# Graph network, second layer: a third picked group of edges a turn, partly on VectorE, and a new form of the one-hot compare

## Chip, cores, metric

The kernel runs on one core of a Trainium2 chip. The metric is the device time of one execution in microseconds, the median of several runs. Shorter is better.

## What is computed

Two layers on a graph of N = 6250 nodes (128 numbers each) and E = 200,000 edges, sorted by destination. Layer 0 is an attention convolution and is not touched. Layer 1, which the change is about, is

```python
e_in = concatenate([x[src], x[dst]], axis=-1)
edge_new = relu(e_in @ We1 + be1) @ We2 + be2
agg = segment_sum(edge_new, dst, num_segments=N)
mesh_new = mlp(concatenate([x, agg], axis=-1), Wn1, bn1, Wn2, bn2)
return x + mesh_new        # and a layer norm around it
```

## The kernel before

Before layer 1's edge loop two tables stand in device memory: `p_table` = x times the upper half of We1, `r_table` = x times the lower half, plus be1. An edge's hidden row is then relu(p_table[src] + r_table[dst]). Since the edges are sorted by destination, a chunk of 1024 edges touches a window of at most W = 80 destinations. There are 196 chunks. They run in 28 turns (`TURNS`) of seven (`SLOTS`), and each of the seven positions u has its own buffers.

A chunk has eight groups of 128 edges. For each group GpSimd (POOL in the profile) issues one indirect DMA (L1744, in `gather`) that fetches 128 rows of `p_table` into `msg[u]`. Chunks at the two positions in `PICKED` = (5, 1) have a *picked* group: the first 128 edges are not gathered. ScalarE (ACT) copies their 128 source columns, one column at a time, from `x1T` (x transposed, in SBUF; the profile calls it hT, whose memory it uses) into `picked[g]` (L1622, in `pick_columns`), in batches of eight: one load of eight indices into registers, then eight copies of 128x1. TensorE multiplies the picked columns by We1 (L1766).

For each chunk:

- SyncE (SP) loads windows and indices up to seven chunks ahead (`load_window`, `load_src_ahead`, `load_picks_ahead`).
- VectorE (DVE) `hots` builds the two one-hot matrices of the next chunk: `in_win` (L1873), `hot` (L1876) and its transpose `hotT` (L1885, for a picked group also L1883).
- TensorE (PE) `edges` multiplies hotT by the window's rows of r_table (L1762). DVE `boths` adds that to the gathered rows, after a wait for the gathers to land (L1899, for a picked group a copy, L1897). ACT `relus` (L1822). PE `sums` multiplies by hot (L1777), ACT `copy_sums` (L1830), PE `turn_back` transposes (L1784, L1785), DVE `add` adds to `acc` (L1909).

Each engine runs a list of these steps written by hand. DVE before: hots(c+1), boths(c), add(c-2). PE before: sums(c-1), turn_back(c-2), edges(c+1). ACT before: picks, copy_sums(c-2), relus(c). POOL waits only for the indices and for `sums` of seven chunks ago. From turn 14 on the node part of finished blocks runs along (`moments`, `normal` with L1570 on DVE).

In `hots` the operands are placed with care: `p_iota` and `p_node` (the window's node numbers, along the row and down the column) lie in PSUM, and hotT is a `scalar_tensor_tensor` of an SBUF tensor, read with a step of 8 or 7 elements, with `p_node` from PSUM:

```python
e.scalar_tensor_tensor(out=hotT_of(c)[:, j0:J, :], in0=dst_row[u][:, j0 * P:CH].rearrange(row_j, j=J - j0),
    scalar=start_b[0:W, bass.ds(number(c), 1)], in1=p_node..., op0=ALU.subtract, op1=ALU.is_equal)
```

Of the kernel before, what the change touches and what calls it, by code (L numbers as in the profile page):

```python
# [16 lines left out]
J = 8  # L17
# [6 lines left out]
PICKED = (5, 1)  # L24
BATCH = 8
BY_ACT = P // BATCH
# [15 lines left out]
def gnn_kernel(nc, x, src, dst, edge_attr, edge_weight, node_vec, time_w, time_b, Wx, bx, Wq, bq, Wk, bk,  # L42
# [28 lines left out]
    with ExitStack() as whole:  # L71
# [1356 lines left out]
        with ExitStack() as ctx:  # L1428
# [15 lines left out]
            node_sq = sb("node_sq", [W, W], ctx=ctx)  # L1444
            in_win = sb("in_win1", [P, J], ctx=ctx)
# [20 lines left out]
            p_nodes = ctx.enter_context(nc.psum_tensor("p_iota", [P, W + 1], F32))  # L1466
            p_iota, p_node = p_nodes[:, 0:W], p_nodes[0:W, W:W + 1]
# [7 lines left out]
            picked_act = sem("picked_act")  # L1475

            def pick_number(g, turn):

                return turn * len(PICKED) + (g - 1) % len(PICKED)
# [98 lines left out]
            def layer1_round(r):  # L1578
# [3 lines left out]
                with ExitStack() as c2:  # L1582
# [6 lines left out]
                    def group_of(c):  # L1589

                        return PICKED.index(c[1]) if at_first and c[1] in PICKED else None

                    def rows_before(c):

                        return gathered_before(c) if group_of(c) is None else c[0] * (16 * (J - 1))

                    def rows_after(c):

                        return gathered(c) if group_of(c) is None else c[0] * (16 * (J - 1)) + 16 * (J - 1)

                    def loaded_by(c):

                        extra = 16 if c[1] in PICKED else 0
                        if at_first:
                            return (c[0] + 1) * (48 + extra)
                        return (c[0] + base) * 48 + 48 + TURNS * extra

                    def pick_columns(e, engine, copy, done, g, turn, first, n, of):

                        if first == 0:  # L1610
                            e.wait_ge(picks_in[g], val(e, turn * 16 + 16))
                            e.sem_inc(passed, 1)
                            if not isinstance(turn, int) or turn > 0:
                                e.wait_ge(edge_full[0], val(e, turn * SLOTS + (PICKED[g] - SLOTS + 1)))
                                e.sem_inc(passed, 1)
                        for b in range(first, first + n):
                            at = b * BATCH
                            _, nodes = nc.values_load_multi_w_load_instructions(  # L1618
                                picks_i[g][0:1, at:at + BATCH], engines=(engine,), min_val=0, max_val=N - 1,
                                skip_runtime_bounds_check_because="the source of an edge is the number of a node")  # L1620
                            for k in range(BATCH):
                                op = copy(picked[g][:, at + k:at + k + 1], x1T[:, bass.ds(nodes[k], 1)])  # L1622
                        if first + n == of:
                            op.then_inc(done, 1)

                    def pick_step(e, engine, copy, done, c, of):

                        per = -(-len(PICKED) * of // SLOTS)
                        at, end = c[1] * per, min((c[1] + 1) * per, len(PICKED) * of)
                        while at < end:  # L1630
                            g = at // of
                            n = min(end, (g + 1) * of) - at
                            turn = c[0] if g == 0 else c[0] + 1
                            if not (isinstance(turn, int) and turn == TURNS):
                                pick_columns(e, engine, copy, done, g, turn, at - g * of, n, of)
                            at += n

                    def pick_first(e, engine, copy, done, of):
                        pick_columns(e, engine, copy, done, 1, 0, 0, of, of)

                    @block.sync
                    def _(e):
# [14 lines left out]
                        def load_picks(g, turn):  # L1657

                            if not isinstance(turn, int) or turn > 0:
                                before = val(e, pick_number(g, turn) - len(PICKED) + 1)  # L1660
                                e.wait_ge(picked_act, before)
                                e.sem_inc(passed, 1)
                            at = val(e, (turn * SLOTS + PICKED[g]) * CH)
                            e.dma_start(picks_i[g][:, :], row(src[bass.ds(at, P)])).then_inc(picks_in[g], 16)

                        def load_picks_ahead(c):

                            i, u = c
                            if u == 2 and not (isinstance(i, int) and i == 0):
                                load_picks(0, i)  # L1670
                            elif u == 5 and not (isinstance(i, int) and i == TURNS - 1):
                                load_picks(1, i + 1)
# [40 lines left out]
                        if at_first:  # L1713
                            for g in (1, 0):
                                load_picks(g, 0)
# [35 lines left out]
                    def _(e):  # L1751
                        def edges(c):
# [5 lines left out]
                            for h in range(2):  # L1758
                                again(e, both_done[h], n0)
                                g = group_of(c) if h == 0 else None  # L1760
                                for j in range(4 * h, 4 * h + 4):
                                    mm = e.matmul(p_edge[h][:, j % 4, :], hotT_of(c)[:, j, :], r_win[u][:, :], start=True, stop=(j > 0 or g is None))  # L1762
                                    if j == 0 and g is not None:
                                        ready = val(e, pick_number(g, c[0]) + 1)
                                        e.wait_ge(picked_act, ready)
                                        mm = e.matmul(p_edge[0][:, 0, :], picked[g][:, :], we1[:, 0, :], start=False, stop=True)  # L1766
                                mm.then_inc(edge_full[h], 1)
# [19 lines left out]
                        def step(c):  # L1787
                            if not is_first(c):
                                sums(shift(c, -1))
                            if not is_first(c) and not is_first(shift(c, -1)):  # L1790
                                turn_back(shift(c, -2))
                            if not is_last(c):
                                edges(shift(c, 1))

# [13 lines left out]
                        sums((TURNS - 1, SLOTS - 1))  # L1808
                        turn_back((TURNS - 1, SLOTS - 2))
# [6 lines left out]
                    def _(e):  # L1816
# [15 lines left out]
                        def step(c):  # L1832
                            if at_first:
                                pick_step(e, mybir.EngineType.Activation, e.copy, picked_act, c, BY_ACT)
                            if not is_first(c) and not is_first(shift(c, -1)):
                                copy_sums(shift(c, -2))
                            relus(c)

                        def step_grouped(c, k):
                            if c[1] == 4:  # L1840
                                relu_hidden(e, k)
                            elif c[1] == 6:
                                roots(e, k)
                            step(c)

                        if at_first:
                            e.sem_inc(hid_done, 1)
                            pick_first(e, mybir.EngineType.Activation, e.copy, picked_act, BY_ACT)
# [3 lines left out]
                        copy_sums((TURNS - 1, SLOTS - 2))  # L1852
# [6 lines left out]
                    def _(e):  # L1859
                        def hots(c):  # L1860
# [21 lines left out]
                            if j0:  # L1882
                                e.scalar_tensor_tensor(out=hotT_of(c)[:, 0, :], in0=dst_row[u][:, 0:P], scalar=start_b[0:W, bass.ds(number(c), 1)],  # L1883
                                                       in1=p_node.broadcast_to([W, P]), op0=ALU.subtract, op1=ALU.is_equal)
                            e.scalar_tensor_tensor(out=hotT_of(c)[:, j0:J, :], in0=dst_row[u][:, j0 * P:CH].rearrange(row_j, j=J - j0),  # L1885
                                                   scalar=start_b[0:W, bass.ds(number(c), 1)], in1=p_node.unsqueeze(2).broadcast_to([W, J - j0, P]),
                                                   op0=ALU.subtract, op1=ALU.is_equal).then_inc(hotT_done, 1)
# [23 lines left out]
                        def step(c):  # L1911
                            if not is_last(c):
                                hots(shift(c, 1))
                            boths(c)
                            if not is_first(c) and not is_first(shift(c, -1)):
                                add(shift(c, -2))

                        if at_first:
# [3 lines left out]
                            e.tensor_reduce(p_node, node_sq[:, :], AX_X, ALU.add).then_inc(fixed, 1)  # L1922
# [11 lines left out]

                        hots((0, 0))
                        if at_first:
                            e.sem_inc(y_done, 1)
# [81 lines left out]
```

## Time and profile before

| | before |
|---|---|
| median of 3 runs | 4092.7 us (4091.31 to 4093.76) |
| the profiled execution | 4090.99 us |
| its span in the profile | 4088.8 us |
| busy: PE, DVE, ACT, POOL | 2902.8, 2493.5, 2497.4, 2964.7 us |

The span is the time between the first and the last instruction of the trace, and the execution's own time is 2.2 us more. A busy time is a sum of an engine's instructions. For POOL the time between two gathers counts as idle, put down to "issue", which means that it waited for nothing that the trace shows.

### The profile page before, as it was taken

To read this page: it belongs to the slowest core of one execution; us is meant where nothing else is said; L and a number is where in the kernel's file an instruction comes from. 1 tells how busy PE (TensorE), PEld (TensorE's weight loads), DVE (VectorE), ACT (ScalarE), POOL (GpSimd) and SP (SyncE) were. 2 spreads that over 40 slices of the span, in tenths; PEclk is the share of its full clock that TensorE was granted. 3 is DMA by queue.
4 is the path that set the end of the run, shared out by engine and by line. 5 is a ranking of instruction groups with operands and counts; after the bars stand their busy time and mean duration, and the time that the engine had idled before them with its cause. 6 is when DMAs were issued, how large, how long until landed. Compare 5 with 4: busy or idle time off the path is not lost. (4 is left out here: it accounts for less than half of the span.)

```text
span 4088.8 us, 90253 instructions
## 1 busy us (share of the span) xinstructions
PE 2902.8 (71%) x18890; PEld 2648.6 (65%) x18891; DVE 2493.5 (61%) x5568; ACT 2497.4 (61%) x10068; POOL 2964.7 (73%) x3137
## 2 busy tenths in 40 slices
PE   6888888888888788888865565655556565666656
PEld 4877777777777777777744555555556555555656
DVE  4877777777777777777765444444444555555544
ACT  3767777777777677777646555455555555555553
POOL 5777777777777777777536777777777777777775
PEclk8999999999999999999987777767767777777777
DMA  6333333333333333333234333333333333333332
GB/s 190 81 81 81 83 81 81 81 82 81 82 80 82 81 84 81 81 81 83 57 108 108 95 90 94 94 91 94 90 94 94 93 99 94 98 97 95 97 99 63
DMA packets 426429, 367.97 MB, mean 90 GB/s; under 512 B 276875, under 2 KB 355163, under 8 KB 426108
## 3 DMA queue, kind: packets, MB, share of 16 engines
q0 software_dynamic: 98240, 214.20, 20.4%
q1 hardware_dynamic: 316720, 143.31, 14.0%
q10 hardware_dynamic: 11214, 8.17, 0.7%
q14 instruction: 230, 1.88, 0.2%
q8 instruction: 25, 0.41, 0.0%
HBM read 343.89 MB, written 21.44 MB: 89 GB/s over the span
## 5 line engine op out<-in xcount | busy, mean ns | idle before, releaser
L724 POOL DMA_INDIRECT he<-h_table,src_i x1563 | 1480.7, 947 | 514.9 <-issue 504.3
L1744 POOL DMA_INDIRECT msg<-p_table,src x1507 | 1422.3, 944 | 467.1 <-issue 461.6
L1777 PE MATMUL p_sumT<-msg,hot 128*80 128x129 f32 x3136 | 595.7, 369 | 688.2 <-ACT sumT L1830 683.7
L1777 PEld LDWEIGHTS p_sumT<-msg,hot 128*80 128x80 f32 x3136 | 542.5, 215 | 725.4 <-issue 533.9
L1622 ACT COPY picked<-hT 128x1 f32 x7168 | 759.9, 187 | 412.4 <-issue 398.3
L1762 PE MATMUL p_edge<-r_win,hotT 80*128 80x128 f32 x3136 | 480.0, 312 | 59.7 <-DVE msg L1899 45.8
L763 PE MATMUL p_score<-qk_two,heT 128*128 128x160 f32 x1568 | 396.7, 336 | 165.4 <-ACT heT L873 163.4
L1762 PEld LDWEIGHTS p_edge<-r_win,hotT 80*128 80x128 f32 x3136 | 452.6, 227 | 63.7 <-issue 63.2
L1899 DVE TENSOR_TENSOR msg<-msg,p_edge 128x512 f32<-128x512 f32 x392 | 243.6, 662 | 377.5 <-DMA msg<-p_table,src 376.4
L765 PE MATMUL p_score<-qk_win,heT 128*128 128x80 f32 x3136 | 465.2, 273 | 0.0
L765 PEld LDWEIGHTS p_score<-qk_win,heT 128*128 128x128 f32 x3136 | 454.3, 200 | 0.0
L1822 ACT ACTIVATE msg<-msg 128x1024 f32<-128x1024 f32 x196 | 207.1, 1057 | 370.2 <-DVE msg L1899 365.7
L1885 DVE SCALAR_TENSOR_TENSOR hotT<-dst_row,start_b,p_iota 80x1024 f32<-80x1024 int32 (+1 forms) x196 | 387.9, 1979 | 5.5 <-PE p_edge L1762 5.4
L763 PEld LDWEIGHTS p_score<-qk_two,heT 128*128 128x128 f32 x1568 | 247.4, 199 | 204.9 <-issue 174.6
L882 ACT ACT_TABLE_LOAD x193 | 247.6, 1283 | 198.1 <-DVE qk L1026 139.7
L789 PE MATMUL p_sum<-he,qk 128*80 128x193 f32 x1792 | 363.2, 363 | 0.0
L1909 DVE TENSOR_TENSOR acc<-acc,p_sum 128x160 f32 x196 | 63.0, 321 | 480.3 <-PE p_sum L1785 461.8
L873 ACT ACTIVATE heT<-p_turn 128x512 f32<-128x512 f32 x588 | 309.7, 592 | 22.6 <-issue 13.3
L789 PEld LDWEIGHTS p_sum<-he,qk 128*80 128x80 f32 x1792 | 294.6, 170 | 36.9
L845 ACT ACTIVATE rest<-feat 128x256 f32<-128x256 f32 x196 | 92.7, 473 | 329.8 <-DVE rest L946 324.5
L987 DVE TENSOR_REDUCE qk<-score 128x80 f32<-128x640 f32 x196 | 248.0, 1266 | 20.3
L847 ACT ACT_TABLE_LOAD x193 | 247.6, 1283 | 3.5
(210 smaller groups left out, 4565.5 us busy)
## 6 DMA issues: line engine op xcount, KB each, us to landing
dst_row<-in_dst_dram SPq DMA_DIRECT2D x196, 320.0 KB
feat<-in_edge_attr_dram SPq DMA_DIRECT2D x196, 128.0 KB
he<-h_table,src_i POOLq DMA_INDIRECT x1563
msg<-p_table,src POOLq DMA_INDIRECT x1507
qk_win<-qk_table SPq DMA_DIRECT2D x196, 40.0 KB
qk_two<-qk_table SPq DMA_DIRECT2D x392, 20.0 KB
r_win<-r_table SPq DMA_DIRECT2D x196, 40.0 KB
qk_table<-qk SPq DMA_DIRECT2D x13, 512.0 KB
```

The source lines that it names most:

```text
L724: e.indirect_dma_start(out=he[u][:, j, 2 * FE:2 * FE + ROW], out_offset=None, in_=h_table[:, :], in_offset=bass.IndirectOffsetOnAxis(ap=sr ...
L763: e.matmul(p_score[h][:, k:k + 2, :], heT2[:, pair * P:(pair + 1) * P], qk_two[u][:, :, :], start=True, stop=False)
L765: mm = e.matmul(p_score[h][:, j % 4, :], heT1[:, j * P:(j + 1) * P], qk_win[u][:, :], start=False, stop=(j % 2 == 1))
L789: mm = e.matmul(p_sumT, prob[:, j, :], he[u][:, j, 0:WIDE], start=(j == 0), stop=(j == J - 1))
L847: e.activation(part, part, ACT.Sin, scale=-2.0 * pi).then_inc(he_done, 1)
L873: e.activation(to, p_turn[q][:, :], ACT.Copy).then_inc(turn_done[q], 1)
L987: e.tensor_reduce(top_j[:, :], score_of(c)[:, :, :].rearrange("p j w -> p w j"), AX_X, ALU.max).then_inc(top_j_done, 1)
L1622: op = copy(picked[g][:, at + k:at + k + 1], x1T[:, bass.ds(nodes[k], 1)])
L1744: e.indirect_dma_start(out=msg[u][:, j, 0:D], out_offset=None, in_=p_table[:, :], in_offset=bass.IndirectOffsetOnAxis(ap=src_i[u][:, j:j + ...
L1762: mm = e.matmul(p_edge[h][:, j % 4, :], hotT_of(c)[:, j, :], r_win[u][:, :], start=True, stop=(j > 0 or g is None))
L1777: mm = e.matmul(p_sumT[:, :], hot_of(c)[:, j, :], msg[u][:, j, 0:D + 1], start=(j == 0), stop=(j == J - 1))
L1885: e.scalar_tensor_tensor(out=hotT_of(c)[:, j0:J, :], in0=dst_row[u][:, j0 * P:CH].rearrange(row_j, j=J - j0), scalar=start_b[0:W, bass.ds( ...
```

## The change

1. `PICKED` = (5, 0, 3): three positions of a turn have a picked group. ACT makes those at 5 and 3 (256 columns a turn, as many as before), DVE that at 0 (128 columns a turn). In turn 0 only position 5 is picked.
2. DVE copies 24 columns in each of the first five steps of a turn and 8 in the sixth. ACT copies 40 in each step, 16 in the last. The loads stay eight indices long.
3. hotT becomes a `tensor_scalar` (SBUF to SBUF, one compare) against `node_b` = start + node number, worked out once for all chunks. `p_node` is gone.
4. Steps: DVE hots(c+1), add(c-2), picks, boths(c). PE edges(c+1), turn_back(c-1), sums(c). ACT copy_sums(c-1), relus(c), picks. SP loads the indices of the three groups at positions 0, 3 and 4.

```diff
-PICKED = (5, 1)
+PICKED = (5, 0, 3)
+BY_ACT = (P, 0, P)
+BY_DVE = tuple(P - n for n in BY_ACT)
...
-                        return PICKED.index(c[1]) if at_first and c[1] in PICKED else None
+                        g = PICKED.index(c[1]) if at_first and c[1] in PICKED else None
+                        return None if g and isinstance(c[0], int) and c[0] == 0 else g
...
+                        per = -(-sum(of) // (BATCH * (SLOTS if of is BY_ACT else SLOTS - 1))) * BATCH
+                        at, end = c[1] * per, min((c[1] + 1) * per, sum(of))
...
-                            if u == 2 and not (isinstance(i, int) and i == 0):
+                            if u == 0 and not (isinstance(i, int) and i == 0):
+                                load_picks(2, i)
+                            elif u == 3 and not (isinstance(i, int) and i == 0):
                                 load_picks(0, i)
-                            elif u == 5 and not (isinstance(i, int) and i == TURNS - 1):
+                            elif u == 4 and not (isinstance(i, int) and i == TURNS - 1):
                                 load_picks(1, i + 1)
...
-                            if not is_first(c):
-                                sums(shift(c, -1))
-                            if not is_first(c) and not is_first(shift(c, -1)):
-                                turn_back(shift(c, -2))
                             if not is_last(c):
                                 edges(shift(c, 1))
+                            if not is_first(c):
+                                turn_back(shift(c, -1))
+                            sums(c)
...
-                            e.scalar_tensor_tensor(out=hotT_of(c)[:, j0:J, :], in0=dst_row[u][:, j0 * P:CH].rearrange(row_j, j=J - j0),
-                                                   scalar=start_b[0:W, bass.ds(number(c), 1)], in1=p_node.unsqueeze(2).broadcast_to([W, J - j0, P]),
-                                                   op0=ALU.subtract, op1=ALU.is_equal).then_inc(hotT_done, 1)
+                                e.tensor_scalar(hotT_of(c)[:, 0, :], dst_row[u][:, 0:P], node_b[:, bass.ds(number(c), 1)], None, ALU.is_equal)
+                            e.tensor_scalar(hotT_of(c)[:, j0:J, :], dst_row[u][:, j0 * P:CH].rearrange(row_j, j=J - j0),
+                                            node_b[:, bass.ds(number(c), 1)], None, ALU.is_equal).then_inc(hotT_done, 1)
...
                             if not is_last(c):
                                 hots(shift(c, 1))
-                            boths(c)
                             if not is_first(c) and not is_first(shift(c, -1)):
                                 add(shift(c, -2))
+                            if at_first:
+                                pick_step(e, mybir.EngineType.DVE, e.tensor_copy, picked_dve, c, BY_DVE)
+                            boths(c)
...
+                        e.tensor_scalar(node_b[:, :], start_b[0:W, :], node_c[:, 0:1], None, ALU.add).then_inc(fixed, 1)
```

## Rows read from the trace of the kernel before

**Rows 1.** The page's chain that ended last, by engine and by line:

```profile
POOL 30%; issue 12%; ACT 1%; PE 1%; ACTq 1%; DMA 1%; DVE 0%; POOLq 0%; DVEq 0%; SPq 0%
```

**Rows 2.** Groups by form, layer 1's gathers: count, busy us, mean ns, idle before:

```profile
L1744 POOL DMA_INDIRECT msg<-p_table,src x1507 | 1422.3, 944 | 467.1 <-issue 461.6 <-PE p_sumT L1777 5.5
```

**Rows 3.** Timeline of POOL, layer 1's first and last gather: start, duration:

```profile
2179.32 1.03 POOL L1744 DMA_INDIRECT msg<-p_table,src  x1 [8.06 <-issue]
...
4059.70 0.94 POOL L1744 DMA_INDIRECT msg<-p_table,src  x1 [0.30 <-issue]
```

**Rows 4.** Groups by form, VectorE's hotT: count, busy us, mean ns:

```profile
L1885 DVE SCALAR_TENSOR_TENSOR hotT<-dst_row,start_b,p_iota 80x1024 f32<-80x1024 int32 x140 | 286.3, 2045 | 5.5 <-PE p_edge L1762 5.4
L1885 DVE SCALAR_TENSOR_TENSOR hotT<-dst_row,start_b,p_iota 80x896 f32<-80x896 int32 x56 | 101.6, 1814 | 0.0
L1883 DVE SCALAR_TENSOR_TENSOR hotT<-dst_row,start_b,p_iota 80x128 f32<-80x128 int32 x56 | 18.9, 337 | 0.0
```

**Rows 5.** Timeline of POOL and VectorE, one chunk's step in layer 1:

```profile
2826.05 0.94 POOL L1744 DMA_INDIRECT msg<-p_table,src  x1 [0.30 <-issue]
2826.06 1.28 DVE L1899 TENSOR_TENSOR msg<-msg,p_edge 128x512 f32<-128x512 f32 x2 [1.95 <-DMA msg<-p_table,src]
...
2828.72 0.32 DVE L1909 TENSOR_TENSOR acc<-acc,p_sum 128x160 f32 x1 [1.38 <-PE p_sum L1785]
2828.96 0.23 DVE L1873 TENSOR_SCALAR in_win<-dst,start_b 128x8 f32<-128x8 int32 x1
2829.22 0.82 DVE L1876 TENSOR_TENSOR hot<-in_win,p_iota 128x640 f32<-128x640 f32 x1
...
2829.96 0.34 DVE L1883 SCALAR_TENSOR_TENSOR hotT<-dst_row,start_b,p_iota 80x128 f32<-80x128 int32 x1
```

**Rows 6.** Timeline of POOL and VectorE at the start of the program:

```profile
13.29 5.64 POOL L280 MEMSET tops_so_far<- 128x6656 f32 x1
...
17.24 1.72 DVE L381 COPY h_rows<-nv_cols 128x4 f32<-128x4 f32 x1
...
21.65 0.17 DVE L381 COPY h_rows<-nv_cols 128x4 f32<-128x4 f32 x1 [1.96 <-DMA h_table<-h_rows]
```

**Rows 7.** Timeline of POOL and VectorE in layer 0, at 552 us:

```profile
551.58 0.94 POOL L724 DMA_INDIRECT he<-h_table,src_i  x1 [0.30 <-issue]
...
552.14 0.51 DVE L941 TENSOR_SCALAR turns_r<-turns 128x256 f32<-128x256 f32 x1
...
552.68 0.43 DVE L946 SCALAR_TENSOR_TENSOR rest<-turns_r,turns 128x256 f32<-128x256 f32 x1
552.83 1.09 POOL L724 DMA_INDIRECT he<-h_table,src_i  x1 [0.30 <-issue]
```

**Rows 8.** The same at 118 us:

```profile
118.47 0.29 DVE L941 TENSOR_SCALAR turns_r<-turns 128x256 f32<-128x256 f32 x1
118.57 1.01 POOL L724 DMA_INDIRECT he<-h_table,src_i  x1 [0.30 <-issue]
```

**Rows 9.** The same at 452 us:

```profile
451.51 0.94 POOL L724 DMA_INDIRECT he<-h_table,src_i  x1 [0.30 <-issue]
...
452.01 0.29 DVE L941 TENSOR_SCALAR turns_r<-turns 128x256 f32<-128x256 f32 x1
```

**Rows 10.** The same in layer 1, at 3468 us:

```profile
3468.34 1.12 DVE L1570 TENSOR_SCALAR o_last<-y_last,mv_last,rstd_last 128x128 f32<-128x128 f32 x4
3469.01 1.01 POOL L1744 DMA_INDIRECT msg<-p_table,src  x1 [0.30 <-issue]
```

**Rows 11.** Timeline of ScalarE, one batch of picks:

```profile
2812.51 0.84 ACT L1622 COPY picked<-hT 128x1 f32 x8 [0.47 <-issue]
```

**Rows 12.** Stretches: length, busy (count) of PE, PEld, DVE, ACT, POOL, then clock, DMA, GB/s:

```profile
3120.00:4060.00 940.00, 585.79 (x3659) 552.94 (x3658) 488.38 (x828) 501.60 (x3678) 710.46 (x754) 0.75 0.36 95
4060.00:4088.80 28.80, 11.90 (x71) 9.34 (x70) 8.60 (x34) 4.10 (x8) 0.65 (x1) 0.74 0.09 24
```

More of the change, by code:

```diff
@@ L23 @@
 FROM = 14
-PICKED = (5, 1)
+PICKED = (5, 0, 3)
+BY_ACT = (P, 0, P)
+BY_DVE = tuple(P - n for n in BY_ACT)
 BATCH = 8
-BY_ACT = P // BATCH
 G = 512
@@ L1444, in gnn_kernel @@
             node_sq = sb("node_sq", [W, W], ctx=ctx)
+            node_c = sb("node_c", [W, 1], ctx=ctx)
+            node_b = sb("node_b", [W, NCH], ctx=ctx)
             in_win = sb("in_win1", [P, J], ctx=ctx)
@@ L1464, in gnn_kernel @@
             p_sum = ctx.enter_context(nc.psum_tensor("p_sum1", [P, 2, W], F32))
-            p_nodes = ctx.enter_context(nc.psum_tensor("p_iota", [P, W + 1], F32))
-            p_iota, p_node = p_nodes[:, 0:W], p_nodes[0:W, W:W + 1]
+            p_iota = ctx.enter_context(nc.psum_tensor("p_iota", [P, W], F32))[:, :]
             p_hid = ctx.enter_context(nc.psum_tensor("p_hid", [P, 512], F32))
@@ L1475, in gnn_kernel, with made @@
             picked_act = sem("picked_act")
-            def pick_number(g, turn):
-                return turn * len(PICKED) + (g - 1) % len(PICKED)
+            picked_dve = sem("picked_dve")
+            def made(of, g, turn):
+                each = sum(n > 0 for n in of)
+                upto = sum(n > 0 for n in of[0:g + 1])
+                return turn * each + (upto + each if g == 0 else upto)
             in_win_done = sem("in_win_done")
@@ L1589, in group_of @@
                     def group_of(c):
-                        return PICKED.index(c[1]) if at_first and c[1] in PICKED else None
+                        g = PICKED.index(c[1]) if at_first and c[1] in PICKED else None
+                        return None if g and isinstance(c[0], int) and c[0] == 0 else g
                     def rows_before(c):
-                        return gathered_before(c) if group_of(c) is None else c[0] * (16 * (J - 1))
+                        if group_of(c) is None:
+                            return gathered_before(c)
+                        return c[0] * (16 * (J - 1)) + (16 if group_of(c) else 0)
                     def rows_after(c):
-                        return gathered(c) if group_of(c) is None else c[0] * (16 * (J - 1)) + 16 * (J - 1)
+                        return gathered(c) if group_of(c) is None else rows_before(c) + 16 * (J - 1)
                     def loaded_by(c):
                         extra = 16 if c[1] in PICKED else 0
+                        whole = 16 if c[1] in PICKED[1:] else 0
                         if at_first:
-                            return (c[0] + 1) * (48 + extra)
-                        return (c[0] + base) * 48 + 48 + TURNS * extra
+                            return (c[0] + 1) * (48 + extra) - whole
+                        return (c[0] + base) * 48 + (48 + TURNS * extra - whole)
                     def pick_columns(e, engine, copy, done, g, turn, first, n, of):
                         if first == 0:
-                            e.wait_ge(picks_in[g], val(e, turn * 16 + 16))
+                            e.wait_ge(picks_in[g], val(e, turn * 16 + (16 if g == 0 else 0)))
                             e.sem_inc(passed, 1)
@@ L1615, in pick_columns @@
                                 e.sem_inc(passed, 1)
-                        for b in range(first, first + n):
-                            at = b * BATCH
+                        start = first + (0 if of is BY_ACT else BY_ACT[g])
+                        for at in range(start, start + n, BATCH):
                             _, nodes = nc.values_load_multi_w_load_instructions(
@@ L1622, in pick_columns @@
                                 op = copy(picked[g][:, at + k:at + k + 1], x1T[:, bass.ds(nodes[k], 1)])
-                        if first + n == of:
+                        if first + n == of[g]:
                             op.then_inc(done, 1)
                     def pick_step(e, engine, copy, done, c, of):
[L1628 to L1632, printed above, removed]
-                            turn = c[0] if g == 0 else c[0] + 1
[L1634 to L1639, printed above, removed]
+                        per = -(-sum(of) // (BATCH * (SLOTS if of is BY_ACT else SLOTS - 1))) * BATCH
+                        at, end = c[1] * per, min((c[1] + 1) * per, sum(of))
+                        for g in range(len(of)):
+                            low = sum(of[0:g])
+                            first, n = max(at - low, 0), min(end - low, of[g]) - max(at - low, 0)
+                            turn = c[0] if g == 0 else c[0] + 1
+                            if n > 0 and not (isinstance(turn, int) and turn == TURNS):
+                                pick_columns(e, engine, copy, done, g, turn, first, n, of)
                     @block.sync
@@ L1659, in load_picks @@
                             if not isinstance(turn, int) or turn > 0:
-                                before = val(e, pick_number(g, turn) - len(PICKED) + 1)
-                                e.wait_ge(picked_act, before)
-                                e.sem_inc(passed, 1)
+                                for done, of in ((picked_act, BY_ACT), (picked_dve, BY_DVE)):
+                                    if of[g]:
+                                        e.wait_ge(done, val(e, made(of, g, turn - 1)))
+                                        e.sem_inc(passed, 1)
                             at = val(e, (turn * SLOTS + PICKED[g]) * CH)
@@ L1713, in _ @@
                         if at_first:
-                            for g in (1, 0):
-                                load_picks(g, 0)
+                            load_picks(0, 0)
                         for u in range(1, SLOTS):
@@ L1763, in edges @@
                                     if j == 0 and g is not None:
-                                        ready = val(e, pick_number(g, c[0]) + 1)
-                                        e.wait_ge(picked_act, ready)
+                                        for done, of in ((picked_act, BY_ACT), (picked_dve, BY_DVE)):
+                                            if of[g]:
+                                                e.wait_ge(done, val(e, made(of, g, c[0])))
                                         mm = e.matmul(p_edge[0][:, 0, :], picked[g][:, :], we1[:, 0, :], start=False, stop=True)
@@ L1807, in _ @@
                             chunks(e, step)
-                        sums((TURNS - 1, SLOTS - 1))
-                        turn_back((TURNS - 1, SLOTS - 2))
                         turn_back((TURNS - 1, SLOTS - 1))
@@ L1830, in copy_sums, with step @@
                             e.activation(sumT[:, :], p_sumT[:, :], ACT.Copy).then_inc(sumT_done, 1)
-                        def step(c):
+                        def step(c, k=None):
+                            if not is_first(c):
+                                copy_sums(shift(c, -1))
+                            relus(c)
+                            if k is not None and c[1] == 4:
+                                relu_hidden(e, k)
                             if at_first:
                                 pick_step(e, mybir.EngineType.Activation, e.copy, picked_act, c, BY_ACT)
-                            if not is_first(c) and not is_first(shift(c, -1)):
-                                copy_sums(shift(c, -2))
-                            relus(c)
                         def step_grouped(c, k):
-                            if c[1] == 4:
-                                relu_hidden(e, k)
-                            elif c[1] == 6:
+                            if c[1] == 6:
                                 roots(e, k)
-                            step(c)
+                            step(c, k)
                         if at_first:
+                            e.sem_inc(picked_act, sum(n > 0 for n in BY_ACT))
                             e.sem_inc(hid_done, 1)
-                            pick_first(e, mybir.EngineType.Activation, e.copy, picked_act, BY_ACT)
                             chunks(e, step, grouped=step_grouped)
@@ L1851, in _ @@
                             chunks(e, step)
-                        copy_sums((TURNS - 1, SLOTS - 2))
                         copy_sums((TURNS - 1, SLOTS - 1))
@@ L1882, in hots @@
                             if j0:
-                                e.scalar_tensor_tensor(out=hotT_of(c)[:, 0, :], in0=dst_row[u][:, 0:P], scalar=start_b[0:W, bass.ds(number(c), 1)],
-                                                       in1=p_node.broadcast_to([W, P]), op0=ALU.subtract, op1=ALU.is_equal)
-                            e.scalar_tensor_tensor(out=hotT_of(c)[:, j0:J, :], in0=dst_row[u][:, j0 * P:CH].rearrange(row_j, j=J - j0),
-                                                   scalar=start_b[0:W, bass.ds(number(c), 1)], in1=p_node.unsqueeze(2).broadcast_to([W, J - j0, P]),
-                                                   op0=ALU.subtract, op1=ALU.is_equal).then_inc(hotT_done, 1)
+                                e.tensor_scalar(hotT_of(c)[:, 0, :], dst_row[u][:, 0:P], node_b[:, bass.ds(number(c), 1)], None, ALU.is_equal)
+                            e.tensor_scalar(hotT_of(c)[:, j0:J, :], dst_row[u][:, j0 * P:CH].rearrange(row_j, j=J - j0),
+                                            node_b[:, bass.ds(number(c), 1)], None, ALU.is_equal).then_inc(hotT_done, 1)
                         def boths(c):
@@ L1921, in _ @@
                             e.wait_ge(fixed, 2)
-                            e.tensor_reduce(p_node, node_sq[:, :], AX_X, ALU.add).then_inc(fixed, 1)
+                            e.tensor_reduce(node_c[:, :], node_sq[:, :], AX_X, ALU.add).then_inc(fixed, 1)
                             e.wait_ge(fixed, 3)
@@ L1933, in step_grouped @@
                                 normal(e, k)
+                        e.tensor_scalar(node_b[:, :], start_b[0:W, :], node_c[:, 0:1], None, ALU.add).then_inc(fixed, 1)
+                        e.wait_ge(fixed, val(e, FIXED + 1 + r))
                         hots((0, 0))
                         if at_first:
+                            e.sem_inc(picked_dve, sum(n > 0 for n in BY_DVE))
                             e.sem_inc(y_done, 1)
```

## Prediction

> **What bounds the kernel.** I read the chain that ended last first: POOL holds 30% of the span, its issue gaps 12%, and no other engine over 1% [rows 1]. The chain is followed back through layer 1 alone, and there it is a row of gathers. The groups say the same: of 467.1 us that POOL idled before its 1507 gathers, 461.6 were its own issue gaps and 5.5 a wait for PE [rows 2]. The first gather starts at 2179.32, the last at 4059.70, so 1506 steps took 1880.4 us, 1.2486 us each [rows 3]. Layer 1 is as long as its gathers. Behind the last one lies a tail of 29 us [rows 12]. The other engines run in the shadow of the gathers: over 940 us of layer 1, VectorE was busy 488 and ScalarE 502 [rows 12].
>
> So two questions decide: how many gathers go, and whether anything stretches the step of those that stay.
>
> **The gathers that go.** Before, 2 x 28 = 56 groups are picked. After, position 5 is picked in 28 turns, positions 0 and 3 in 27: 82. 26 gathers less, at 1.2486 us: **-32.5 us**. If the chain stays on POOL, this is certain.
>
> **ScalarE** copies 256 columns a turn as before. A batch of eight takes 0.84 us and 0.47 before it [rows 11]: five batches are 6.6 us a step, plus about 1.3 for the relu and the copy of the sums, under the 8.7 us (seven gathers) of a short chunk. Its relu now comes ahead of the picks, which only brings things forward. 0.
>
> **VectorE's picks.** 27 x 16 = 432 batches. The trace shows no such copy there; the nearest is a COPY of 128x4 at 0.17 [rows 6]. From below I take ScalarE's 0.10 per copy, from above 0.17 each, plus 0.47 for the loads: 1.3 to 1.8 us a batch, 21 to 29 us a turn. VectorE is busy 488.38 / 940 x 67.4 (54 gathers) = 35 us a turn [rows 12]. 64 with the picks stands against 53 x 1.2486 = 66.2. It fits even if hotT gets no faster. In position 0 the picks wait for indices that SP issues only when that chunk's rows have landed, with `boths`, relu and sums queued behind them; POOL needs those sums only seven chunks (some 66 us) later, so a lag of one chunk costs 0. SP's 27 more index loads pass through a queue that runs ahead by chunks: 0.
>
> **hotT, the part I think decides.** Now 2.05 us for 1024 elements and 1.81 for 896, a slope of 1.8 ns per element, where the form without a step (128 elements in 0.34) leaves room for about 1 ns [rows 4]. The new form has one SBUF source and an SBUF result. What do such operations do beside POOL?
>
> - A COPY of 128x4 between SBUF tensors, 0.17 us by itself, took 1.72: issued at 17.24, it ended at 18.96, when POOL's memset (13.29 + 5.64 = 18.93) ended [rows 6]. The two exclude each other.
> - The gathers exclude it too. L941, a tensor_scalar in SBUF, takes 0.29 when it starts 0.50 into a gather [rows 9] and 0.51 when it starts at 0.56 [rows 7]: there is a stretch, up to about 0.75 us into a gather, in which it has to wait.
> - It works the other way as well. L941 running from 118.47 to 118.76 lay across the start of a gather at 118.57, and this gather took 1.01 in place of 0.94: it was stretched by 0.07, VectorE's end at 0.19 less 0.12 [rows 8]. L946, with two SBUF sources, ended 0.28 into a gather: 1.09, again end less 0.12 to 0.13 [rows 7]. Every such collision in the trace that starts ahead of the gather follows this line, up to 0.23.
>
> The kernel before keeps this to the short operations: hotT has its second source in PSUM, and POOL's step in layer 1 doesn't move beside it. The change gives hotT the exclusive form, and long. [...] Where it falls: `boths` starts with a gather (2826.06 on 2826.05 [rows 5]; 134 of the 141 that waited for rows began within 0.13 us of one). It takes 1.2 us to the next operation, and `in_win` and `hot` come at distances of 0.26 and 0.74 [rows 5]. So hotT starts 2.20 us after a gather's start, 0.95 into the next, and lies across the one after. [...] I take 0.50, between the long and the short form, in 196 chunks: **+98 us**. Bounds: 0 (the new form isn't exclusive, or a long hold does less than the line of short ones says) and 0.71 x 196 = +139.
>
> [...]
>
> [...] 432 bursts of small SBUF copies. The nearest row is the chain of four L1570, 1.12 us long across a gather's start, which cost 0.07 [rows 10]; other such chains cost 0. Bounds 0 and 0.07 x 432 = 30; I take 0.02 each: **+8**. The shorter queue for PE in the tail (sums of the last chunk stand behind less): **-2**.
>
> Sum on the profiled execution: 4091.0 - 32.5 + 98 + 8 - 2 = 4162.5. The median of the runs is 1.7 above that execution: **4164 us**.
>
> **Rivals.**
>
> 1. *Faster: the gathers don't feel hotT.* The new form runs in a mode that leaves POOL alone (a stepped int32 source), or a gather has slack that the short collisions don't show. For it: L941 at 0.50 into a gather ends at 0.79 without a stretch [rows 9], so the middle of a gather has 0.1 to 0.3 us of slack. Against: [rows 6 to 8]. It gives 4092.7 - 32.5 + 8 - 2 = 4066, down to 4058 with no cost of the copies. The point from which it decides is 32.5 / 196 = 0.17 us of stretch per chunk.
> 2. *No change: a short hold.* hotT takes 0.75 or less, VectorE lags behind the rows so that its starts drift, and 0.15 to 0.2 us are lost a chunk: 4092.7 - 32.5 + 34 + 0 to 8 = 4094 to 4102.
> [...]
> 4. *Slower: VectorE becomes the bound.* From 66.2 - 29 = 37 us for 16 batches on, 2.3 us a batch. Every copy that waits 0.2 us for POOL's stretch would bring that near. At 3 us a batch: (29 + 48 - 66) x 27 = +300. Against: only a fifth of a gather is such a stretch.
>
> **Chances and range.** Slower by hotT's hold (mine and rival 3) 0.53, rival 4 0.03, rival 1 0.35, rival 2 0.09, of which 0.07 lies within 0.2% (8 us, about what a measurement of this kernel can tell from no change) and the rest above. That makes faster 0.35, same 0.07, slower 0.58. My own case reaches from 4125 to 4212 (bounds 0.33 and 0.71 with the copies at 8 to 15). The range that holds 8 in 10 has to take in rival 1: 4056 to 4212.
>
> **What would show it.** Right: L1744 x1481; L1885 as TENSOR_SCALAR of 0.75 to 1.2 us; about one gather in eight with a duration of 1.2 to 1.7 in place of 0.94, always the one that hotT lies across; a mean of L1744 near 1015 ns. Wrong: gathers all at 0.94 to 0.95 with hotT across their start (rival 1), or hotT still near 2 us. Rival 4 would show as POOL waiting for `sums` (L1777).

## The result, and the profile after

| | before | after |
|---|---|---|
| median | 4093.2 us (4 runs) | 4122.8 us (4116.2 to 4126.1, 4 runs) |
| span of the profiled execution | 4088.8 us | 4123.0 us |
| layer 1's gathers | 1507 | 1481 |

The changed kernel is slower by 0.71% (ratio 1.0071, 95% interval 1.0058 to 1.0084), some 30 us. I had forecast 71 us. The direction and the cause were right, the size was not: I had counted the cost in 196 chunks, and it arises in 114.

Three words recur below. A *hold* is the time that one VectorE instruction takes of the kind that lengthens POOL's gathers, as one below to 1.75 us in place of 0.94. What the two engines exclude each other from is called the port: a name, the traces show the longer times alone. The *stretch* is what a gather takes beyond its usual 0.94 us. The *rows* of a hotT are its groups of 128 elements: eight, or seven in a chunk with a picked group.

The page's groups and the groups by form of the changed kernel (count, busy us, mean ns, idle before), beside [rows 2] and [rows 4]:

```profile
L1751 POOL DMA_INDIRECT msg<-p_table,src x1481 | 1459.5, 985 | 459.2 <-issue 458.3 <-PE p_sumT L1785 0.9
...
L1888 DVE TENSOR_SCALAR hotT<-dst_row,node_b 80x896 f32<-80x896 int32 x82 | 149.5, 1823 | 0.0
L1888 DVE TENSOR_SCALAR hotT<-dst_row,node_b 80x1024 f32<-80x1024 int32 x114 | 133.2, 1169 | 0.0
L1631 DVE COPY picked<-hT 128x1 f32 x3456 | 411.0, 153 | 356.2 <-issue 350.1 <-DMA picks_i<-in_src_dram 6.0
```

26 gathers are gone, but the mean of those that stay rose from 944 to 985 ns: 1481 x 41 ns = 61 us. POOL still waits for nobody (0.9 us for PE). The first surprise stands in the two rows of hotT. Both are the new tensor_scalar. With 1024 elements (8 rows of 128) it takes 1.17 us. With 896 (7 rows, the chunks with a picked group) it takes 1.82, as the old form did (1.81). From one size to the next in the runs below, the even row counts cost 0.94 ns an element (2 rows 0.447 us, 8 rows 1.169) and the odd ones 1.83 (3 rows 0.898, 5 rows 1.367). I call the first two elements at a time and the second one at a time; that is a reading of these rates.

The timeline of the changed kernel (start, duration) beside an 8-row hotT that starts late in a gather:

```profile
2808.88 0.94 POOL L1751 DMA_INDIRECT msg<-p_table,src  x1 [0.30 <-issue]
2809.43 1.17 DVE L1888 TENSOR_SCALAR hotT<-dst_row,node_b 80x1024 f32<-80x1024 int32 x1
2810.12 1.31 POOL L1751 DMA_INDIRECT msg<-p_table,src  x1 [0.30 <-issue]
```

It ends at 2810.60, 0.48 into the gather of 2810.12. That one takes 1.31 in place of 0.94: the stretch is the end less 0.11. This is the line of [rows 7, 8], which the trace of before had only up to a stretch of 0.23. The same beside one that starts in the first half of a gather:

```profile
2822.97 1.75 POOL L1751 DMA_INDIRECT msg<-p_table,src  x1 [0.30 <-issue]
2823.44 1.17 DVE L1888 TENSOR_SCALAR hotT<-dst_row,node_b 80x1024 f32<-80x1024 int32 x1
2825.03 0.94 POOL L1751 DMA_INDIRECT msg<-p_table,src  x1 [0.30 <-issue]
```

hotT started 0.47 into the gather and ended at 2824.61; the gather ended at 2824.72, 0.11 later. This is the case that the trace of before never showed: none of its stretched gathers was one in which the hold began. And beside a 7-row hotT:

```profile
2803.63 1.83 DVE L1888 TENSOR_SCALAR hotT<-dst_row,node_b 80x896 f32<-80x896 int32 x1
2803.88 0.95 POOL L1751 DMA_INDIRECT msg<-p_table,src  x1 [0.30 <-issue]
2805.13 0.94 POOL L1751 DMA_INDIRECT msg<-p_table,src  x1 [0.30 <-issue]
```

1.8 us of the same instruction across a whole gather and into the next, and neither moves. Gather by gather, the 114 8-row hotTs account for 61 us of stretch (0.54 each, all but one from 0.28 to 0.92), the 82 7-row ones for less than 0.1 us in all.

First and last gather (beside [rows 3]):

```profile
2183.93 1.03 POOL L1751 DMA_INDIRECT msg<-p_table,src  x1 [8.04 <-issue]
...
4093.66 0.95 POOL L1751 DMA_INDIRECT msg<-p_table,src  x1 [0.31 <-issue]
```

1909.7 us between them, before 1880.4. So the 34.2 us between the spans are 26 steps less (-32.5), stretches (+62, what is left of the 1909.7), a tail of 29.3 in place of 29.1 (+0.2), and 4.6 us ahead of the first gather. That last part is no work of the change: in the nine traces of this study layer 1's first gather starts anywhere from 2176.2 to 2187.8.

### The profile page after: what moved, and what is told of

The parts are those of the page before. It is cut to its first block and busy times, and to the rows that moved or that the text cites. A ratio compares the mean times of both kernels' runs of the same rounds, so it can differ in the third digit from the quotient of the medians.

```text
span 4123.0 us, 97903 instructions
## 1 busy us (share of the span) xinstructions
PE 3009.2 (73%) x18942; PEld 2735.5 (66%) x18943; DVE 2796.5 (68%) x9077; ACT 2473.3 (60%) x9940; POOL 3002.5 (73%) x3111
## 5 line engine op out<-in xcount | busy, mean ns | idle before, releaser
L1751 POOL DMA_INDIRECT msg<-p_table,src x1481 | 1459.5, 985 | 459.2 <-issue 458.3
L1769 PE MATMUL p_edge<-r_win,hotT 80*128 80x128 f32 x3136 | 610.6, 367 | 645.7 <-DVE msg L1901 631.8
L1769 PEld LDWEIGHTS p_edge<-r_win,hotT 80*128 80x128 f32 x3136 | 558.3, 272 | 691.6 <-issue 393.6
L1631 ACT COPY picked<-hT 128x1 f32 x7040 | 744.5, 187 | 311.3 <-issue 311.3
L1631 DVE COPY picked<-hT 128x1 f32 x3456 | 411.0, 153 | 356.2 <-issue 350.1
L1785 PE MATMUL p_sumT<-msg,hot 128*80 128x129 f32 x3136 | 554.4, 351 | 18.0 <-ACT msg L1827 18.0
L1785 PEld LDWEIGHTS p_sumT<-msg,hot 128*80 128x80 f32 x3136 | 524.1, 209 | 26.3 <-ACT msg L1827 25.5
L1888 DVE TENSOR_SCALAR hotT<-dst_row,node_b 80x1024 f32<-80x1024 int32 (+1 forms) x196 | 282.7, 1443 | 0.0
L1901 DVE TENSOR_TENSOR msg<-msg,p_edge 128x512 f32<-128x512 f32 (+1 forms) x392 | 239.8, 653 | 35.4 <-DMA msg<-p_table,src 29.7
```

Of the source, the lines that this page charges most:

```text
L1751: e.indirect_dma_start(out=msg[u][:, j, 0:D], out_offset=None, in_=p_table[:, :], in_offset=bass.IndirectOffsetOnAxis(ap=src_i[u][:, j:j + ...
L1785: mm = e.matmul(p_sumT[:, :], hot_of(c)[:, j, :], msg[u][:, j, 0:D + 1], start=(j == 0), stop=(j == J - 1))
L1888: e.tensor_scalar(hotT_of(c)[:, j0:J, :], dst_row[u][:, j0 * P:CH].rearrange(row_j, j=J - j0), node_b[:, bass.ds(number(c), 1)], None, ALU ...
```

## The experiments

The times of e1 to e4 are compared with 4093.6 us for before, those of e5 to e7 with 4095.0, each measured on the same chip.

**e1: hotT with its second operand in PSUM again, all else as changed.**

```diff
-    e.tensor_scalar(hotT_of(c)[:, j0:J, :], ..., node_b[...], None, ALU.is_equal)
+    e.scalar_tensor_tensor(out=hotT_of(c)[:, j0:J, :], ..., scalar=start_b[...], in1=p_node..., op0=ALU.subtract, op1=ALU.is_equal)
```

> The changed kernel with one part undone: hotT is again the scalar_tensor_tensor with its second operand in PSUM. Everything else of the change stays (82 picked groups, VectorE's picks, the new order). Theory P (the port): all 114 gathers' worth of stretch (60.6 us in the trace of the changed kernel) goes, the durations of L1744's successor go back to 0.94 everywhere, and the time falls to 4062 us (4056 to 4068). Rival V (VectorE is the bound with its picks, and needs the faster hotT): hotT is longer by 0.87 us in 114 chunks, POOL begins to wait for the sums, and the time stays above 4100.

Measured: 4057.9 us (4056.5 to 4064.8), ratio to before 0.9913 (0.9898 to 0.9928). Its groups by form:

```profile
L1752 POOL DMA_INDIRECT msg<-p_table,src x1481 | 1398.0, 944 | 459.2 <-issue 458.0 <-PE p_sumT L1786 1.2
...
L1890 DVE SCALAR_TENSOR_TENSOR hotT<-dst_row,start_b,p_iota 80x1024 f32<-80x1024 int32 x114 | 236.0, 2071 | 0.0
```

VectorE is busy 103 us more with hotT (236.0 against 133.2), and the kernel is 65 us faster than the changed one. The gathers are back at 944 ns. POOL waits 1.2 us for the sums: VectorE isn't the bound. This version beats both kernels.

**e2: the kernel before with only hotT changed.** The edit of e1 the other way round.

> The kernel before with only hotT changed to the tensor_scalar against node_b, no third group, old order. Theory P: the 140 chunks without a picked group have an 8-row hotT that holds the port 1.17 us and stretches a gather; at the 0.53 us each of the changed kernel 74 us, 4167 us (4150 to 4195, by where hotT falls in the gather's period). The 56 chunks with a picked group have 7 rows at 1.82 us and cost nothing. Rival V: no change, 4093.

Measured: 4175.0 us (4171.0 to 4183.0), ratio 1.0203 (1.0189 to 1.0217). Its groups by form:

```profile
L1745 POOL DMA_INDIRECT msg<-p_table,src x1507 | 1501.6, 996 | 466.9 <-issue 460.5 <-PE p_sumT L1778 6.4
...
L1885 DVE TENSOR_SCALAR hotT<-dst_row,node_b 80x1024 f32<-80x1024 int32 x140 | 161.2, 1151 | 12.1 <-PE p_edge L1763 12.1
L1885 DVE TENSOR_SCALAR hotT<-dst_row,node_b 80x896 f32<-80x896 int32 x56 | 101.6, 1814 | 0.0
```

A VectorE operation made 0.9 us faster in 140 chunks costs 81 us. In the trace it is 0.56 us a chunk, 79 us in all.

**e3: hotT as 5 rows and 3 rows**, same operation and operands, in SBUF.

```diff
+    for j1, j2 in ((1, J),) if j0 else ((0, 5), (5, J)):
+        op = e.tensor_scalar(hotT_of(c)[:, j1:j2, :], rows[:, j1 - j0:j2 - j0, :], node_b[...], None, ALU.is_equal)
```

> The changed kernel, with the 8-row hotT written as two tensor_scalars of 5 and 3 rows: same operation, same operands, in SBUF, no PSUM. If it is the two-element form (taken with an even number of rows) and not the operation that holds the port, both pieces run at 1.8 ns an element like the 7-row one (together 2.0 to 2.2 us), no gather is stretched, and the time is that of the first experiment, 4062 us (4056 to 4070). If any SBUF to SBUF tensor_scalar holds it, 4120 or more.

Measured: 4060.1 us (4057.5 to 4062.4), ratio 0.9920 (0.9907 to 0.9934). Its groups by form:

```profile
L1751 POOL DMA_INDIRECT msg<-p_table,src x1481 | 1398.3, 944 | 459.2 <-issue 458.0 <-PE p_sumT L1785 1.2
...
L1890 DVE TENSOR_SCALAR hotT<-dst_row,node_b 80x640 f32<-80x640 int32 x114 | 155.8, 1367 | 0.0
L1890 DVE TENSOR_SCALAR hotT<-dst_row,node_b 80x384 f32<-80x384 int32 x114 | 102.3, 898 | 0.0
```

5 and 3 rows run at 1.8 ns an element, 2.27 us together, and stretch nothing. So it isn't enough that a tensor_scalar runs between SBUF tensors: of this operation only the fast form (8 rows in 1.17 us, gathers at 985 ns in the mean) keeps POOL out, the slow one (gathers at 944) doesn't. This is shown for one source; L946 in [rows 7] has two in SBUF and stretched a gather as well (1.09 us in place of 0.94).

**e4: the source of hotT read without a step.** The one-hot columns then stand for other edges, the amount of work is the same.

```diff
-    row_j = "w (j p) -> w j p" if is_last(c) else "w (p j) -> w j p"
+    row_j = "w (j p) -> w j p"
```

> The changed kernel with hotT's source read without a step (so the one-hot columns stand for other edges than they should; the amount of work is the same). It tells how the stretch follows the length of the hold. Theory P: the 8-row form takes 0.75 us in place of 1.17, the stretch is its end less 0.12 where it lies across a gather's start and less where it doesn't, on average 0.2 to 0.3 us in 114 chunks: 23 to 34 us in place of 61, so 4085 to 4096 us. A cost per operation whatever its length would leave 4120.

Measured: 4094.2 us (4090.1 to 4101.4), ratio to before 0.9998 (0.9989 to 1.0007). Its groups by form:

```profile
L1751 POOL DMA_INDIRECT msg<-p_table,src x1481 | 1435.2, 969 | 459.1 <-issue 459.1
...
L1888 DVE TENSOR_SCALAR hotT<-dst_row,node_b 80x1024 f32<-80x1024 int32 x114 | 89.0, 781 | 0.0
L1888 DVE TENSOR_SCALAR hotT<-dst_row,node_b 80x896 f32<-80x896 int32 x82 | 56.3, 687 | 0.0
```

The total fits, but my count in it was wrong: without the step the 7-row form is as fast an element as the 8-row one (0.69 us for 896 elements, 0.78 for 1024), and all 196 hotTs hold the port. They cost 37 us (23.5 in the 114 8-row ones, 13.5 in the 82 7-row ones), 0.19 a chunk, against 0.54 for the 1.17 us form. A hold that is some 0.4 us shorter costs a third as much. One of 0.7 us that begins early in a gather leaves it alone; the same hold begun 0.47 into a gather stretches it by 0.39. Both are from e4's timeline:

```profile
2834.22 0.94 POOL L1751 DMA_INDIRECT msg<-p_table,src  x1 [0.30 <-issue]
2834.24 0.74 DVE L1888 TENSOR_SCALAR hotT<-dst_row,node_b 80x1024 f32<-80x1024 int32 x1
...
2273.98 1.33 POOL L1751 DMA_INDIRECT msg<-p_table,src  x1 [0.30 <-issue]
2274.45 0.74 DVE L1888 TENSOR_SCALAR hotT<-dst_row,node_b 80x1024 f32<-80x1024 int32 x1
```

**e5: the 8-row hotT as four pieces of two rows.** The edit of e3 with ((0, 2), (2, 4), (4, 6), (6, J)).

> The changed kernel with the 8-row hotT written as four tensor_scalars of two rows each. They keep the two-element form but hold the port about 0.45 us at a time, so a gather can get in between. Theory P with the rule end less 0.12: a piece that lies across a gather's start costs up to 0.33 us, 0.05 to 0.2 us a chunk, 6 to 23 us over the 4060 of the versions without holds: 4064 to 4084 us. If it is the sum of the hold that counts and not its longest piece, 4120 or more.

Measured: 4078.5 us (4073.6 to 4081.0), ratio 0.9957 (0.9944 to 0.9971). The trace has 17 us of stretch, 0.15 a chunk, none over 0.28. The sum of the hold is longer than in the changed kernel:

```profile
L1890 DVE TENSOR_SCALAR hotT<-dst_row,node_b 80x256 f32<-80x256 int32 x456 | 176.5, 447 | 0.0
```

The 456 pieces are busy for 176.5 us (204 by count and mean, since neighbours overlap in the trace), against 133 for the whole ones, and cost 17 us of stretch against 61. So the price doesn't follow the sum of the holds, but how long one instruction keeps a gather out.

**e6: the kernel before with only the new order of the steps.**

```diff
-    sums(c-1); turn_back(c-2); edges(c+1)        # TensorE
+    edges(c+1); turn_back(c-1); sums(c)
-    picks; copy_sums(c-2); relus(c)              # ScalarE
+    copy_sums(c-1); relus(c); picks
-    hots(c+1); boths(c); add(c-2)                # VectorE
+    hots(c+1); add(c-2); boths(c)
```

> The kernel before with only the new order of the steps (TensorE edges, turn_back, sums; ScalarE copy_sums, relu, picks; VectorE add ahead of boths), two picked groups, old hotT. The gathers set the time and nothing they wait for is nearer: 4093 us, at most 3 less from the tail. If the order had a gain of its own that the holds hid, it shows here as 4085 or less; if it costs, as 4100 or more.

The diff gives the lists of steps in short. Measured: 4096.3 us (4090.5 to 4098.7) beside 4095.0 for before, ratio 0.9998 (0.9989 to 1.0007). The order by itself is worth nothing that this can tell. Whether VectorE's picks need it wasn't tried.

**e7: e1 without VectorE's group.**

```diff
-PICKED = (5, 0, 3)
-BY_ACT = (P, 0, P)
+PICKED = (5, 3)
+BY_ACT = (P, P)
```

> The kernel of the first experiment (hotT with PSUM operand, new order) without VectorE's group: positions 5 and 3 picked by ScalarE alone, 55 groups. If the pick copies on VectorE cost the gathers nothing, the third group's gain is its 27 gathers at 1.2486, 33.7 us: 4058 + 34 = 4092 us. If the 3456 copies stretch gathers or hold something up, the difference to the first experiment is smaller than 34 by that cost, down to 4 for the 0.07 us a burst of my upper bound.

Measured: 4092.9 us (4086.7 to 4096.7), ratio 0.9993 (0.9984 to 1.0002). Its groups by form:

```profile
L1750 POOL DMA_INDIRECT msg<-p_table,src x1508 | 1423.6, 944 | 467.4 <-issue 467.4
```

Against e1 the medians differ by 35.0 us, but the two ran on different chips. Each against before on its own chip, e1 is 35.7 us faster and e7 2.1, which makes 33.6 for 27 gathers of 1.2486 (33.7). The 3456 copies on VectorE cost the gathers nothing: e1, which has them, shows 0.2 us of stretch in all. Why they don't, though they too run between SBUF tensors, wasn't tried.

## Why the prediction was half right

- **The gathers that go, -32.5 us: right.** 26 x 1.2486; e1 against e7 shows the same price for 27.
- **The bound stays on POOL: right** in every run (at most 6.4 us of waiting for PE).
- **VectorE's picks fit: right.** Eight copies take 0.95 us and in the median 0.59 us goes by ahead of them, 1.55 a batch, inside my 1.3 to 1.8. With all waits it is 411.0 + 356.2 us for 432 batches, 1.78 each. POOL waited 0.9 us for the sums, so rival 4 didn't come. Its sum had a slip: it set out from 29 us of other work a turn, where I had read 35 just above, and with 35 VectorE would be full from 2.0 us a batch and not from 2.3.
- **hotT holds POOL out: right in kind.** e1 takes it away (-65 us), e2 makes it alone (+81). The price of 0.54 us a chunk stands beside my 0.50, in part by luck. No run shows the 0.50, nor its bounds 0.33 and 0.71. They come from a short and a long form of hotT whose lengths I estimated, and the 0.50 is between the two. In their place the runs showed 8 rows at 1.17 us with 0.54 a chunk here, and at 0.78 with 0.19 in e4. And I placed hotT at a point in the gather's period where hotT mostly doesn't start: 0.95 into a gather, 1.17 us would end 0.87 into the next and cost 0.75 by end less 0.12.
- **The term that failed is its count.** I wrote "in 196 chunks: +98 us". The 82 chunks with a picked group have a 7-row hotT of 1.82 us, and these cost less than 0.1 us in all. The run has 114 stretching hotTs, one for 13 gathers and not for 8. With 114 chunks the term is 114 x 0.54 = 62, and 114 x 0.50 = 57 with my own price: the sum would have been 4123, and 4122.8 was measured. It would have been so close by luck: the 5 us that my price lacks are made up by the 6 of +8 and -2, which didn't come. I had [rows 4] apart by form, 140 of 1024 and 56 of 896 elements, and carried the exclusive form over to both without asking whether it comes with an odd number of rows. The bounds of the term should have had a case for that.
- **The phase argument was wrong, and it moved the price by less than the count did.** I placed hotT 0.95 into a gather since `boths` starts with one. This needs VectorE to wait for rows in `boths`; before, it did so for 376 us (the page's group of L1899), now for 30:

```profile
L1901 DVE TENSOR_TENSOR msg<-msg,p_edge 128x512 f32<-128x512 f32 x310 | 202.0, 682 | 35.4 <-DMA msg<-p_table,src 29.7 <-issue 5.1
```

My own sum had VectorE busy for 64 of 66.2 us a turn, which leaves hardly any such wait. Counted in the timelines, 29 of the changed kernel's 114 8-row hotTs start 0.8 to 1.2 us into a gather, with 0.67 us of stretch each; the other 85 cost 0.49. Waiting for rows isn't enough either: before, 43 of 140 start there, since `add` with its wait for PE stands between `boths` and hotT [rows 5], and e2, in that order, has 45 of 140 and 0.56 each. Only the new order without picks on VectorE puts it in my place, 123 of 140 in e6 and 123 of 141 in e7, as here in e6:

```profile
2232.84 1.28 DVE L1895 TENSOR_TENSOR msg<-msg,p_edge 128x512 f32<-128x512 f32 x2 [4.76 <-DMA msg<-p_table,src]
2232.85 0.95 POOL L1744 DMA_INDIRECT msg<-p_table,src  x1 [0.30 <-issue]
...
2234.10 0.95 POOL L1744 DMA_INDIRECT msg<-p_table,src  x1 [0.30 <-issue]
...
2235.08 2.14 DVE L1881 SCALAR_TENSOR_TENSOR hotT<-dst_row,start_b,p_iota 80x1024 f32<-80x1024 int32 x1
```

The picks of the change spread the starts again.
- **Pick copies +8 and the tail -2:** measured 0 and 0.2. I priced a burst of 128x1 copies by the chain of four 128x128 [rows 10], whose instructions are some 0.28 us each and not 0.15.
- **Rival 1** (the gathers don't feel it) is refuted by e1 and e2 together. **Rival 2's** short hold exists, as e4 (0.78 us; the rival's 0.75 was my estimate). Its 4094 to 4102 fits e4's 4094.2, but not this kernel, whose hold is 1.17 us. **Rival 3** stands in the chances for a hold shorter than mine, at 0.33 a chunk; no run shows that price, and over the starts that e4 has it is 0.19.
- **The line of end less 0.12 was half of what there is.** It holds where the hold only lies across a gather's start: that gather ends 0.83 after VectorE's end (2811.43 after 2810.60). Where the hold began inside the gather, as at 2823.44, the gather ends 0.11 after VectorE's end (2824.72 after 2824.61). From the rows I had only the first case and took it for all there is.

## What to carry to other kernels

Beside indirect DMAs on GpSimd, a faster VectorE instruction can be a loss (hotT of 8 rows from 2.05 to 1.15 us cost 81 us in e2): look at how long one instruction keeps POOL out, not at VectorE's busy time, and when POOL sets the time, try the long one-source operation in a slower form that leaves POOL alone. Here an operand in PSUM (e1, 2.07 us) and odd numbers of rows read with a step (e3, 2.27 us for both pieces) both did, with the gathers at 944 ns, for about 100 us more of VectorE's time (103 in e1, 125 in e3). When a cost per instruction is multiplied by a count, take the count by form, and ask for each form whether the mechanism applies. Of a change with several parts, one part can pay 0.9% and another take 1.6%; undo each alone before the whole is judged.

## What the hardware showed that I had not expected

- The same tensor_scalar with stepped source: 8 rows 1.17 us, 7 rows 1.82, 5 rows 1.37, 3 rows 0.90, 2 rows 0.45. The even counts run at 0.94 ns an element and stretch gathers (61 us in the changed kernel, 17 in e5); the odd ones run at 1.83 and don't (less than 0.1 us for the 7-row ones, gathers at 944 ns in e3). One row without a step (L1887) also goes fast, 0.28 us alone in place of 0.34. Where it started 0.46 to 0.67 into a gather of the changed kernel it took up to 0.53, and the gather stayed at 0.94. Without the step, 7 rows took 0.69 us and cost 13.5 us of stretch in 82 chunks (e4). Why the step decides for 7 rows wasn't tried further.
- What a hold costs depends on where it lies in a gather's 0.94 us. In e4, a hold from 0.02 to 0.76 into a gather was free and one from 0.47 to 1.21 cost 0.39; in the changed kernel, one that began 0.55 into a gather left that gather at 0.94 and stretched the next (2808.88 and 2810.12). Of e4's 8-row holds that began in the first 0.4 us of a gather, those that ended by 0.81 cost it nothing, and those that ended from 0.90 on made it end 0.12 after them.
